# Top-2 stage of a four-part transformer step: rows gathered four slots ahead, b2 as one product with the combine matrix, routing ahead of the weight splits

## The chip, the core and the metric

The kernel runs on one core of a Trainium2 chip. Its engines are TensorE (PE; its weight loads are shown as PEld), VectorE (DVE), ScalarE (ACT), GpSimd (POOL) and SyncE (SP), which here issues DMAs. Each engine runs its own instructions in order and waits on semaphores for the others. The metric is the device time of one execution in microseconds (us).

## What is computed

Four residual parts follow one another on x of 4 x 256 rows of 256 (1024 tokens): a feed-forward part with experts chosen by token id, a routed one with 16 experts, an attention with 16 heads, and at the end a Top-2 mixture of 8 experts, which the change is about:

```python
x = x + _L0_xattn_ref(_layernorm(x), itok, ctx, ctx, ctx)
x = x + _L0_ffn_ref(_layernorm(x), ...)
x = x + _L1_xattn_ref(_layernorm(x), ctx, ...)
x = x + _L1_ffn_ref(_layernorm(x), gate_w, gate_b, w1, b1, w2, b2)

def _L1_ffn_ref(...):            # E = 8 experts, K = 2, D = 256, F = 1024
    gate_probs = softmax(x @ gate_w + gate_b)
    weights, selected = top_k(gate_probs, 2)
    weights = weights / sum(weights)
    comb = zeros((n, E)).at[arange(n)[:, None], selected].set(weights)
    h = gelu(einsum('nd,edf->enf', x, w1) + b1[:, None, :])
    expert_out = einsum('enf,efd->end', h, w2) + b2[:, None, :]
    out = einsum('ne,end->nd', comb, expert_out)
```

## The kernel before

Rows stand in 8 tiles of 128 tokens. Every float32 operand of a product is split into a high part (ACT, a copy to fp32r) and a low part (DVE, the difference), and a product is three matmuls (`product`, L85: high x low, low x high, high x high).

The last stage is `top2_ffn` (L1445). Its first half is the routing. `Norm` normalizes x: the first four tiles within the last steps of attention (`step`, L1357: moments at step 5, normalization at 7), the other four at the start of this stage (L1875, L1878). SP stores the normalized rows h to DRAM (`store_h`, L1429). PE computes the logits (L1700, L1703), ACT copies them (L1641), PE transposes them (L1706), DVE picks the two best of each token (`choose`, L1770), and `weights`, `places` and `row_map` give each of the 2048 picks a place in one of 15 slots of 256 rows: 8 slots, one per expert, and 7 for experts that have more rows than one slot holds (`SLOTS`, L49). A row of a slot is found by products of 0/1 matrices (L1721): for every slot row, the token and the weight's high and low part. In ACT's queue the splits of the first two weight pieces stand ahead of the logits' copies (L1637, L1638).

The second half is a loop over the 15 slots, four units (pairs of 128-wide chunks of F) each, 60 units. POOL gathers a slot's 256 rows by two indirect DMAs from DRAM (`gather`, L1554) into a ring of two, PE turns them (`turn`, L1658, L1664) one slot ahead of use, at the first unit of the slot before (L1732), then `up` and `down` make 24 matmuls a unit of 256 columns each. ACT applies gelu with the expert's b1 as bias (L1621); DVE ends a slot with `add` (L1759): y = row weight x the product + weighted b2. POOL multiplies the weighted b2 ahead (`weigh_b2`, L1564) and adds y onto the output in DRAM by two indirect DMAs (`scatter`, L1574), each slot's after the one before has landed. POOL's queue in the loop is

```python
for i in range(SLOTS):
    weigh_b2(i)
    if i + 2 < SLOTS:
        gather(i + 2)
    scatter(i)
```

SP (L1526) stores x to the output, then loads each expert's weights in four pieces of 512 KB into a ring of eight, and after the first piece of a slot its b1 and b2 (132 KB, broadcast over the partitions), which waits until the slot two before has used its own. A weight piece is split four units ahead of use.

Of the kernel before, what the change touches and what calls it, by code (L numbers as in the profile page):

```python
# [13 lines left out]
F32 = mybir.dt.float32  # L14
# [83 lines left out]
class Norm:  # L98
# [18 lines left out]
    def vector_moments(self, v, half):  # L117
        tiles = range(HT * half, HT * half + HT)
        for t in tiles:
            v.bn_stats(self.stats[:, t, :], self.x[:, t, :]).then_inc(self.moments_done, 1)  # L120
        for t in tiles:
            v.wait_ge(self.moments_done, HT * half + t + 1)
            v.bn_aggr(self.moments[:, t, :], self.stats[:, t, :]).then_inc(self.moments_done, 1)

# [684 lines left out]
def attention(nc, banks, x, hT, ctxT, ident, dram, weights, norm, next_norm, next_start):  # L809
# [26 lines left out]
    with ExitStack() as ctx:  # L836
# [90 lines left out]
        def _(p):  # L927
# [36 lines left out]
            next_start.split(p)  # L964

# [269 lines left out]
        def _(v):  # L1235
# [121 lines left out]
            def step(g, b, n, kv):  # L1357
# [11 lines left out]
                if is_step(g, n, 10):  # L1369
                    next_norm.vector_lo(v, 0)  # L1370
                if n == 0:
                    if lies(g - 1):
                        oT_lo(g - 1, 0)
                    if b == 2 and lies(g + 2):
                        split_lo(kv + 1, 1)
# [28 lines left out]
class Top2Start:  # L1404


    def __init__(self, sb, sem, dram, h_rows):
# [5 lines left out]
        self.ones16 = sb("d_ones_bf16", [P, P], BF16)  # L1413
        self.small_loaded = sem("d_small_loaded")
# [7 lines left out]
                      (self.tables[:], dram["tables"], self.small_loaded)]  # L1422
# [12 lines left out]
    def split(self, p):  # L1435
# [3 lines left out]
        p.wait_ge(self.small_loaded, 32)  # L1439
# [5 lines left out]
def top2_ffn(nc, banks, x, hT, ident, dram, out, start, norm):  # L1445
# [13 lines left out]
    EXTRA = CHUNKS + D  # L1459
    LEAD = PAIRS  # L1460
    PICKS = TILES * KDTOP
    ROWS = 2 * SLOTS
    with ExitStack() as ctx:
# [7 lines left out]
        extra = sb("d_b1_b2", [P, 2, EXTRA], F32)  # L1471
        rows = sb("d_rows", [P, 2, 2, D], F32)
# [3 lines left out]
        wb2 = sb("d_weighted_b2", [P, 2, 2, D], F32)  # L1476
# [14 lines left out]
        values = sb("d_values", [P, PICKS, 3], F32)  # L1491
# [9 lines left out]
        tile_values = sb("d_tile_values", [P, PICKS, 3, ROWS], F32R)  # L1501
# [10 lines left out]
        names = """logitsT_done logitsT_copied logits_done gap_ready second_ready hit_ready counts_done  # L1512
            counts_copied rank_done placed rowmap_done gather_ready scatter_ready weight_ready
            slots_ready out_set w_hi w_lo turned hs_hi hs_lo up_done gelu_ready aT_hi aT_lo down_done
            wb2_ready y_ready scattered"""
# [3 lines left out]
        extra_loaded = [sem(f"d_extra_loaded{i}") for i in range(2)]  # L1519
        gathered = [sem(f"d_gathered{i}") for i in range(2)]  # L1520
# [4 lines left out]
        @block.sync  # L1525
        def _(sp):  # L1526
            start.store_h(sp, norm, 1)
            sp.dma_start(out[0:B * S].rearrange("(t p) d -> p t d", p=P), x[:]).then_inc(s["out_set"], 16)
            for i in range(SLOTS):
                if i < ED:  # L1530
                    one = dram["wd"][i]
                else:
                    if i == ED:
                        sp.wait_ge(s["slots_ready"], 1)
                    expert = sp.value_load(slot_expert[0:1, i - ED:i - ED + 1], min_val=0, max_val=ED - 1)
                    one = dram["wd"][bass.ds(expert, 1)].rearrange("a p n -> (a p) n")
                for j in range(PAIRS):
                    q = i * PAIRS + j
                    if q >= RING:
                        sp.wait_ge(s["w_lo"], q - RING + 1)  # L1540
                    sp.dma_start(raw[:, q % RING], one[:, j * PIECE:(j + 1) * PIECE])\
                        .then_inc(raw_loaded[q % RING], 16)
                    if j == 0:
                        if i >= 2:
                            sp.wait_ge(s["gelu_ready"], (i - 1) * CHUNKS)
                            sp.wait_ge(s["wb2_ready"], 2 * (i - 1))
                        sp.dma_start(extra[:, i % 2], one[:, PAIRS * PIECE:]).then_inc(extra_loaded[i % 2], 16)
            sp.wait_ge(s["scattered"], 32 * SLOTS)

        @block.gpsimd  # L1550
        def _(p):
            norm.gpsimd(p, 1)

            def gather(i):  # L1554

                if i >= 2:
                    p.wait_ge(s["turned"], i - 1)
                for t in range(2):
                    p.indirect_dma_start(  # L1559
                        out=rows[:, i % 2, t, :], out_offset=None, in_=start.h_rows,  # L1560
                        in_offset=bass.IndirectOffsetOnAxis(ap=gather_index[:, 2 * i + t:2 * i + t + 1], axis=0),
                    ).then_inc(gathered[i % 2], 16)

            def weigh_b2(i):  # L1564

                p.wait_ge(extra_loaded[i % 2], 16 * (i // 2 + 1))
                if i >= 2:
                    p.wait_ge(s["y_ready"], 2 * (i - 1))
                for t in range(2):
                    p.tensor_scalar(wb2[:, i % 2, t, :], extra[:, i % 2, CHUNKS:],  # L1570
                                    row_weight[:, 2 * i + t:2 * i + t + 1], None,
                                    ALU.mult).then_inc(s["wb2_ready"], 1)
# [15 lines left out]
            gather(0)  # L1588
            gather(1)
            p.wait_ge(s["weight_ready"], 1)  # L1590
            p.wait_ge(s["scatter_ready"], 1)
            p.wait_ge(s["out_set"], 16)
            for i in range(SLOTS):
                weigh_b2(i)
                if i + 2 < SLOTS:
                    gather(i + 2)
                scatter(i)
# [10 lines left out]
        def _(act):  # L1608
# [4 lines left out]
            def unit(q):  # L1613
                i, j, ring = q // PAIRS, q % PAIRS, q % 3
                if j == 0:
                    act.wait_ge(extra_loaded[i % 2], 16 * (i // 2 + 1))
                for c in range(2):
                    act.wait_ge(s["up_done"], q + 1)
                    if q >= 3:
# [3 lines left out]
                                   bias=extra[:, i % 2, 2 * j + c:2 * j + c + 1]).then_inc(s["gelu_ready"], 1)  # L1623
# [11 lines left out]

            norm.scalar_hi(act, 1)
            split_w(0)  # L1637
            split_w(1)  # L1638
            for half in range(2):
                act.wait_ge(s["logitsT_done"], half + 1)  # L1640
                act.activation(logitsT[:, half], banks[4 + half][0:ED, :], ACT.Copy).then_inc(s["logitsT_copied"], 1)  # L1641
            act.wait_ge(s["gap_ready"], 1)
            act.activation(second[:], gap[:], ACT.Exp).then_inc(s["second_ready"], 1)
            act.wait_ge(s["counts_done"], 1)
            act.activation(counts16[:], banks[7][:, 0:P], ACT.Copy).then_inc(s["counts_copied"], 1)
# [11 lines left out]
        def _(pe):  # L1657
            def turn(i):  # L1658
                pe.wait_ge(gathered[i % 2], 32 * (i // 2 + 1))
                if i >= 2:  # L1660
                    pe.wait_ge(s["hs_lo"], i - 1)
                for k in range(KD):
                    for t in range(2):
                        ins = pe.transpose(banks[6 + i % 2][:, (k * 2 + t) * P:(k * 2 + t + 1) * P],  # L1664
                                           rows[:, i % 2, t, k * P:(k + 1) * P], ident[:])
                ins.then_inc(s["turned"], 1)

            def up(q):
# [5 lines left out]
                if q >= 4:  # L1674
                    pe.wait_ge(s["gelu_ready"], 2 * (q - 3))
                for c in range(2):
# [7 lines left out]
            def down(q):  # L1684
                i, j = q // PAIRS, q % PAIRS
                pe.wait_ge(s["aT_lo"], q + 1)
                if j == 0 and i >= 2:
                    pe.wait_ge(s["y_ready"], 2 * (i - 1))
# [8 lines left out]

            pe.wait_ge(s["gw_lo"], 1)
            norm.wait_half(pe, 0)
            logits_transposed(pe, banks[4][0:ED, :], hT, gw, ED, 0).then_inc(s["logitsT_done"], 1)  # L1700
            norm.tensor(pe, 1)
            norm.wait_half(pe, 1)
            logits_transposed(pe, banks[5][0:ED, :], hT, gw, ED, 1).then_inc(s["logitsT_done"], 1)  # L1703
            for t in range(TILES):
                pe.wait_ge(s["logitsT_copied"], t // HT + 1)
                ins = pe.transpose(banks[6][:, t * ED:t * ED + ED],  # L1706
                                   logitsT[:, t // HT, t % HT * P:t % HT * P + P], ident[0:ED, 0:ED])
            ins.then_inc(s["logits_done"], 1)

            pe.wait_ge(start.constants_ready, 3)  # L1710
            pe.wait_ge(s["hit_ready"], 1)
            hits = hit16[:].rearrange("p i e -> p (i e)")
            pe.matmul(banks[7][:, 0:P], hits, start.ones16[:], start=True, stop=True).then_inc(s["counts_done"], 1)
# [3 lines left out]
                      skip_group_check=True).then_inc(s["rank_done"], 1)  # L1717
            for u in range(PICKS):
                if u % (PICKS // 2) == 0:
                    pe.wait_ge(s["placed"], 2 * u // PICKS + 1)  # L1720
                ins = pe.matmul(banks[1][:, 0:3 * ROWS], row_hit[:, u, :],  # L1721
                                tile_values[:, u].rearrange("p v r -> p (v r)"),
                                start=u == 0, stop=u == PICKS - 1)
            ins.then_inc(s["rowmap_done"], 1)
# [14 lines left out]
        def _(v):  # L1739
# [19 lines left out]
            def add(i):  # L1759

                v.wait_ge(s["down_done"], (i + 1) * PAIRS)
                v.wait_ge(s["wb2_ready"], 2 * (i + 1))
                if i >= 2:
                    v.wait_ge(s["scattered"], 32 * (i - 1))
                for t in range(2):
                    v.scalar_tensor_tensor(y[:, i % 2, t, :], Y[i % 2][:, t * D:(t + 1) * D],  # L1766
                                           row_weight[:, 2 * i + t:2 * i + t + 1], wb2[:, i % 2, t, :],
                                           ALU.mult, ALU.add).then_inc(s["y_ready"], 1)

            def choose():  # L1770

                v.wait_ge(s["logits_done"], 1)
                own.tick(v.tensor_tensor(logits[:], banks[6][:, 0:TILES * ED].rearrange("p (t e) -> p t e", e=ED),
                                         gate[:, None, KD * ED:].to_broadcast([P, TILES, ED]), ALU.add))
                own.settle(v)
                for t in range(TILES):
                    own.tick(v.max(best[:, t, :], logits[:, t, :]))
                own.settle(v)
                v.tensor_tensor(gap[:], best[:, :, 1], best[:, :, 0], ALU.subtract).then_inc(s["gap_ready"], 1)
# [223 lines left out]
```

## Time and profile before

| | us |
|---|---|
| median of 3 runs (lowest, highest) | 983.34 (979.13, 986.8) |
| the profiled execution | 986.78 |
| its span in the profile | 985.0 |
| PE, DVE, ACT, POOL busy | 827.5, 746.0, 534.6, 394.9 |
| end of attention, where the last stage's first statistics start | 707.0 |
| first matmul of slot 0 | 746.8 |

The profile shows one execution. Rows name line, engine, operation, and what is written from what is read; "x4" is a count; what stands in brackets is the idle time before and who ended it. PEclk is the share of full clock that TensorE was granted. In the chain of waits each row is start, duration, and what the end of the kernel waited for.

### The profile page before, as it was taken

How to read it: one execution, taken by the hardware profiler on the slowest of the kernel's cores; microseconds unless marked ns; L12 is line 12 of the kernel's file. 1: busy time of each engine (PE TensorE's matmuls, PEld its weight loads, DVE VectorE, ACT ScalarE, POOL GpSimd, SP SyncE). 2: the span in 40 equal slices, each digit the busy share in tenths (PEclk: the TensorE clock that was granted, in tenths of full speed). 3: DMA queues.
4: the chain of work that ended last, by engine and by line, in shares of the span. 5: the costliest groups of instructions: out<-in, count | busy, mean ns of one | idle time of the engine just before them, and what ended most of it. 6: DMA issues, size and time to landing. Idle time of an engine off the chain costs nothing. (4 is left out here: it accounts for less than half of the span.)

```text
span 985.0 us, 16517 instructions
## 1 busy us (share of the span) xinstructions
PE 827.5 (84%) x5143; PEld 711.1 (72%) x5143; DVE 746.0 (76%) x1575; ACT 534.6 (54%) x1076; POOL 394.9 (40%) x432
## 2 busy tenths in 40 slices
PE   3998999997679899988989899999737779777976
PEld 2776788886567778777767777776527779777975
DVE  5774988888979988989879888887655667545753
ACT  2114222231368776777667777777425557545752
POOL 3001222223545544555445544550103654557444
PEclk9898999997889999999999999999957899878979
DMA  5000111101000100000001000000162664657552
GB/s 204 1 1 33 32 48 48 48 33 43 1 1 23 43 1 1 15 13 40 2 1 35 0 0 1 1 1 1 41 249 66 192 208 135 205 136 210 143 165 28
DMA packets 24347, 60.31 MB, mean 61 GB/s; under 512 B 3344, under 2 KB 11792, under 8 KB 23760
## 3 DMA queue, kind: packets, MB, share of 16 engines
q1 hardware_dynamic: 18224, 50.51, 14.8%
q0 software_dynamic: 5760, 7.87, 5.2%
q10 hardware_dynamic: 288, 1.05, 0.3%
q8 instruction: 32, 0.52, 0.2%
q14 instruction: 43, 0.35, 0.1%
HBM read 53.39 MB, written 6.03 MB: 60 GB/s over the span
## 5 line engine op out<-in xcount | busy, mean ns | idle before, releaser
L1031 ACT ACTIVATE PT_hi<-bank 128x384 fp32r<-128x384 f32 (+1 forms) x128 | 70.3, 549 | 82.8 <-PE bank L1140 82.7
L1024 ACT ACTIVATE probs<-probs,exp_rtotal 128x384 f32<-128x384 f32 (+1 forms) x128 | 85.9, 671 | 27.5 <-DVE exp_rtotal L1316 25.5
L1298 DVE TENSOR_REDUCE negmax<-bank 128x1 f32<-128x384 f32 (+1 forms) x128 | 78.8, 616 | 26.2 <-PE bank L1131 23.2
L1580 POOL DMA_INDIRECT out_x<-d_y_rows,d_scatter_index x30 | 52.4, 1746 | 105.4 <-DVE d_y_rows L1766 100.8
L1017 ACT ACTIVATE probs<-bank,exp_bias,r 128x384 f32<-128x384 f32 (+1 forms) x128 | 92.4, 722 | 3.9 <-issue 2.2
L1309 DVE TENSOR_TENSOR PT_lo<-bank,PT_hi 128x384 fp32r<-128x384 f32 (+1 forms) x128 | 78.9, 617 | 17.1 <-ACT PT_hi L1031 14.5
L946 POOL TENSOR_TENSOR r<-means,c_minus_half 128x6 f32<-128x6 f32 x32 | 46.0, 1436 | 102.1 <-DVE means L1260 102.1
L1746 DVE TENSOR_TENSOR d_w_lo<-d_w_raw,d_w_hi 128x1024 fp32r<-128x1024 f32 x60 | 74.1, 1237 | 16.1 <-ACT d_w_hi L1611 15.4
L1140 PE MATMUL bank<-ident,probs 128*128 128x128 f32 x448 | 72.5, 279 | 12.5 <-ACT probs L1024 12.1
L937 POOL TENSOR_TENSOR squares<-q_rows 128x512 f32<-128x512 f32 x32 | 34.2, 1069 | 100.1 <-ACT kv_rows L987 98.9
L88 PE MATMUL bank<-d_hT_of_slot_hi,d_w_lo 128*128 128x256 f32 x240 | 72.8, 303 | 1.5 <-DVE d_hT_of_slot_lo L1756 1.5
L89 PE MATMUL bank<-d_hT_of_slot_lo,d_w_hi 128*128 128x256 f32 x240 | 70.9, 295 | 0.0
L90 PE MATMUL bank<-d_hT_of_slot_hi,d_w_hi 128*128 128x256 f32 x240 | 70.8, 295 | 0.0
L1140 PEld LDWEIGHTS bank<-ident,probs 128*128 128x128 f32 x448 | 52.3, 142 | 24.9 <-ACT probs L1024 17.9
L1621 ACT ACTIVATE d_gelu<-bank,d_b_b 128x256 f32<-128x256 f32 x120 | 50.5, 472 | 36.5 <-PE bank L90 36.5
L88 PE MATMUL bank<-d_w_hi,d_aT_lo 128*128 128x256 f32 x240 | 68.4, 285 | 0.0
L89 PE MATMUL bank<-d_w_lo,d_aT_hi 128*128 128x256 f32 x240 | 68.0, 284 | 0.0
L90 PE MATMUL bank<-d_w_hi,d_aT_hi 128*128 128x256 f32 x240 | 67.8, 282 | 0.0
L1751 DVE TENSOR_TENSOR d_aT_lo<-d_gelu,d_aT_hi 128x512 fp32r<-128x512 f32 x60 | 41.7, 696 | 31.8 <-ACT d_aT_hi L1627 31.8
L88 PE MATMUL bank<-kT_hi,qT_lo 128*128 128x384 f32 (+1 forms) x128 | 56.3, 440 | 9.5 <-ACT probs L1017 9.4
L691 DVE SCALAR_TENSOR_TENSOR x<-bank,b_comb_of_expert,x 128x256 f32<-128x256 f32 x136 | 56.3, 477 | 3.2 <-PE bank L90 1.3
L88 PE MATMUL bank<-hT_hi,b_w_lo 128*128 128x512 f32 x136 | 55.4, 407 | 3.7 <-PEq L241 2.8
(254 smaller groups left out, 2928.6 us busy)
## 6 DMA issues: line engine op xcount, KB each, us to landing
d_w_raw<-in_wd SPq DMA_DIRECT2D x60, 512.0 KB, 5.9
b_w_raw<-in_wb SPq DMA_DIRECT2D x17, 384.0 KB, 3.0
c_w_raw<-in_wqkv SPq DMA_DIRECT2D x4, 1024.0 KB, 4.9
c_wo_raw<-in_wo SPq DMA_DIRECT2D x4, 512.0 KB, 4.1
d_b_b<-in_wd SPq DMA_DIRECT2D x15, 132.0 KB, 2.1
ctxT_raw<-in_ctxT ACTq DMA_DIRECT2D x2, 512.0 KB, 6.8
x<-in_x SPq DMA_DIRECT2D x2, 512.0 KB, 6.9
h_rows<-h SPq DMA_DIRECT2D x2, 512.0 KB, 3.0
```

The source lines that it names most:

```text
L88: pe.matmul(out, ll, rh, start=first, stop=False, skip_group_check=shared)
L89: pe.matmul(out, lh, rl, start=False, stop=False, skip_group_check=shared)
L90: return pe.matmul(out, lh, rh, start=False, stop=last, skip_group_check=shared)
L691: v.scalar_tensor_tensor(x[:, t, :], y, mine[:, slot, t:t + 1], x[:, t, :], ALU.mult, ALU.add).then_inc(added, 1)
L1017: act.activation(probs[:, slot, 0:keys], banks[slot][:, 0:keys], ACT.Exp, bias=bias[:, slot:slot + 1], scale=r[:, b % 4, n % 2, n // 2:n / ...
L1024: act.activation(probs[:, slot, 0:keys], probs[:, slot, 0:keys], ACT.Copy, scale=rtotal[:, slot:slot + 1]).then_inc(s["probs_ready"], 1)
L1031: act.activation(PT[0][:, n // 4, 0:kt, n // 2 % 2, j * P:j * P + P], banks[2 + j][:, 0:kt * P].rearrange("p (k n) -> p k n", k=kt), ACT.C ...
L1140: ins = pe.transpose(banks[2 + j][:, k * P:k * P + P], probs[:, j, k * P:k * P + P], ident[:])
L1298: v.tensor_reduce(negmax[:, slot:slot + 1], banks[slot][:, 0:keys], AX_X, ALU.max, negate=True).then_inc(s["negmax_done"], 1)
L1309: v.tensor_tensor(PT[1][at], banks[2 + j][:, 0:kt * P].rearrange("p (k n) -> p k n", k=kt), f32(PT[0][at]), ALU.subtract).then_inc(s["pT_l ...
L1580: p.indirect_dma_start(out=out, in_=y[:, i % 2, t, :], in_offset=None, compute_op=ALU.add, out_offset=bass.IndirectOffsetOnAxis(ap=scatter ...
L1746: v.tensor_tensor(w[1][:, q % RING], raw[:, q % RING], f32(w[0][:, q % RING]), ALU.subtract).then_inc(s["w_lo"], 1)
```

## The change

- *Gathers four slots ahead.* The ring of gathered rows has four slots (`AHEAD`); four gathers are issued at the start, then gather(i + 4) before scatter(i).
- *b2 once.* `weigh_b2`, its tile and its loads are gone. A combine matrix (token x expert, the weights) is built on DVE, transposed on PE, copied by ACT, and multiplied by b2 (8 x 256, float32, not split) in eight products; DVE adds the results to x, and x is stored to the output after that. `add` only scales.
- *b1 once.* The eight experts' b1 are loaded with the stage's small tensors during attention, the seven further slots' by seven small DMAs once their experts are known.
- *Routing reordered.* Tiles 4 and 5 are normalized as a pair of their own, with statistics in attention's last steps. Logits are copied, transposed and chosen by halves, and ACT's and DVE's weight splits stand behind. The row map has a token product of its own; the weights' product comes behind it. A gelu of one column stands ahead on ACT, which loads the table. SP loads the first four pieces ahead of the store of h.

```diff
@@ Norm, attention
+    def vector_moments_of_pair(self, v, pair):
+        tiles = range(HT + 2 * pair, HT + 2 * pair + 2)
+        for t in tiles:
+            v.bn_stats(self.stats[:, t, :], self.x[:, t, :]).then_inc(self.moments_done, 1)
...
+            next_norm.gpsimd_of_pair(p, 0)
...
+                if is_step(g, n, 11):
+                    v.wait_ge(s["out_added"], GROUPS - 1)
+                    next_norm.vector_moments_of_pair(v, 0)
@@ Top2Start: loads during attention
+                      (self.b1[:], dram["b1"].rearrange("e p c -> p e c"), self.small_loaded),
+                      (self.b2[:], dram["b2"], self.small_loaded)]
@@ top2_ffn
+    AHEAD = 4
-        rows = sb("d_rows", [P, 2, 2, D], F32)
+        rows = sb("d_rows", [P, AHEAD, 2, D], F32)
@@ SP
+            for q in range(PAIRS):
+                piece(q, dram["wd"][0])
             start.store_h(sp, norm, 1)
+            for q in range(PAIRS, 3 * PAIRS):
+                piece(q, dram["wd"][q // PAIRS])
+            sp.wait_ge(s["b2_added"], 4)
             sp.dma_start(out[0:B * S].rearrange("(t p) d -> p t d", p=P), x[:]).then_inc(s["out_set"], 16)
...
+            for q in range(3 * PAIRS, ED * PAIRS):
+                piece(q, dram["wd"][q // PAIRS])
+            sp.wait_ge(s["slots_ready"], 1)
+            experts = [sp.value_load(slot_expert[0:1, i:i + 1], min_val=0, max_val=ED - 1) for i in range(SLOTS - ED)]
...
-                    if j == 0:
-                        if i >= 2:
-                            sp.wait_ge(s["gelu_ready"], (i - 1) * CHUNKS)
-                            sp.wait_ge(s["wb2_ready"], 2 * (i - 1))
-                        sp.dma_start(extra[:, i % 2], one[:, PAIRS * PIECE:]).then_inc(extra_loaded[i % 2], 16)
@@ POOL
-            gather(0)
-            gather(1)
-            p.wait_ge(s["weight_ready"], 1)
+            for i in range(AHEAD):
+                gather(i)
             p.wait_ge(s["scatter_ready"], 1)
             p.wait_ge(s["out_set"], 16)
             for i in range(SLOTS):
-                weigh_b2(i)
-                if i + 2 < SLOTS:
-                    gather(i + 2)
+                if i + AHEAD < SLOTS:
+                    gather(i + AHEAD)
                 scatter(i)
@@ ACT
+            copy_logitsT(0)
             norm.scalar_hi(act, 1)
+            copy_logitsT(1)
...
+            act.activation(warm[:], ident[:, 0:1], ACT.Gelu_apprx_tanh)
             split_w(0)
             split_w(1)
+            act.wait_ge(s["route_matmuls"], routed["combineT"])
             for half in range(2):
+                act.activation(logitsT[:, half], banks[6 + half][0:ED, :], ACT.Copy).then_inc(s["combineT_copied"], 1)
             split_w(2)
             split_w(3)
@@ PE: row map, then
+            for t in range(TILES):
+                ins = pe.transpose(banks[6 + t // HT][0:ED, t % HT * P:t % HT * P + P], combine[:, t, :], ident[:])
...
+            for u in range(PICKS):
+                ins = pe.matmul(banks[0][:, 0:2 * ROWS], row_hit[:, u, :],
+                                tile_weight[:, u].rearrange("p v r -> p (v r)"),
+                                start=u == 0, stop=u == PICKS - 1)
...
+                ins = pe.matmul(banks[2 + t // 2][:, t % 2 * D:t % 2 * D + D],
+                                logitsT[:, t // HT, t % HT * P:t % HT * P + P], start.b2[:],
+                                start=t % 2 == 0, stop=t % 2 == 1, skip_group_check=True)
...
             turn(0)
@@ DVE
+                    v.tensor_scalar(y[:, i % 2, t, :], Y[i % 2][:, t * D:(t + 1) * D],
+                                    row_weight[:, 2 * i + t:2 * i + t + 1], None, ALU.mult).then_inc(s["y_ready"], 1)
...
+                v.tensor_tensor(x[:, 2 * i:2 * i + 2, :], x[:, 2 * i:2 * i + 2, :],
+                                banks[2 + i][:].rearrange("p (t d) -> p t d", t=2), ALU.add).then_inc(s["b2_added"], 1)
...
+            norm.vector_normalize_pair(v, 0)
+            norm.vector_normalize_pair(v, 1)
             norm.vector_lo(v, 1)
+            choose(0)
+            choose(1)
+            weights()
+            places()
+            combined()
+            row_tokens()
+            place_weights()
             w_lo(0)
             w_lo(1)
-            choose()
-            weights()
-            places()
-            row_map()
+            row_weights()
+            for i in range(4):
+                add_b2(i)
             w_lo(2)
             w_lo(3)
             turn_lo(0)
```

## Rows read from the trace of the kernel before

**Rows 1.** Busy time by stage: stretch, length, five engines, granted clock, DMA share, GB/s.

```profile
600.00:690.00 90.00, 82.79 (x514) 66.75 (x514) 75.93 (x176) 68.58 (x154) 34.30 (x46) 0.98 0.00 1
736.00:746.80 10.80, 3.03 (x12) 2.48 (x13) 4.18 (x11) 0.60 (x1) 6.76 (x6) 0.50 0.16 49
764.37:975.15 210.78, 171.32 (x1365) 169.93 (x1364) 128.24 (x161) 122.56 (x213) 116.29 (x80) 0.89 0.59 163
826.97:838.59 11.62, 10.79 (x93) 10.59 (x91) 9.68 (x14) 8.89 (x16) 10.09 (x6) 1.00 0.50 123
```

**Rows 2.** Waits, 746 to 985: who for whom, us in total, times, longest.

```profile
PE bank L1664 <- DMA d_rows<-h_rows,d_gather_index: 39.4, 6, 7.5
```

**Rows 3.** Chain of waits, from y of slot 4 to the rows of slot 7.

```profile
826.18 0.89 DVE d_y_rows L1766 x2
...
827.33 1.83 POOL out_x L1580
...
831.04 2.28 POOL d_weighted_b L1570 x2
...
834.57 1.39 POOL d_rows L1559
...
836.27 6.83 DMA d_rows<-h_rows,d_gather_index
```

**Rows 4.** Timeline of DVE: y of slots 0, 5, 13 and 14.

```profile
764.37 0.48 DVE L1766 SCALAR_TENSOR_TENSOR d_y_rows<-bank,d_row_weight,d_weighted_b 128x256 f32<-128x256 f32 x1
...
837.80 0.48 DVE L1766 SCALAR_TENSOR_TENSOR d_y_rows<-bank,d_row_weight,d_weighted_b 128x256 f32<-128x256 f32 x1 [0.44 <-PE bank L90]
...
966.87 0.48 DVE L1766 SCALAR_TENSOR_TENSOR d_y_rows<-bank,d_row_weight,d_weighted_b 128x256 f32<-128x256 f32 x1 [1.63 <-PE bank L90]
...
975.15 0.48 DVE L1766 SCALAR_TENSOR_TENSOR d_y_rows<-bank,d_row_weight,d_weighted_b 128x256 f32<-128x256 f32 x1 [1.85 <-PE bank L90]
```

**Rows 5.** Chain of waits: one of slot 0's first matmuls,.

```profile
747.37 0.21 PE bank L89
```

**Rows 6.** DMA landings of the gathers (L1559) first, of the scatters (L1580) second.

```profile
DMA to landing us min/median/max: 2.7/4.1/8.9
DMA to landing us min/median/max: 3.7/4.1/7.4
```

**Rows 7.** Chain of waits from the end of attention to slot 0's first matmul.

```profile
707.02 1.41 DVE ln_stats L120 x4
...
710.38 1.40 DVE h L144 x4
...
715.28 6.34 DMA d_w_raw<-in_wd
...
722.70 0.48 ACT gate_logitsT L1641
723.23 1.08 PE bank L1706 x8
...
725.45 1.11 DVE d_index L1781 x8
...
731.68 0.92 DVE d_tile_values L1845
...
735.98 1.95 PE bank L1721 x8
...
744.20 1.13 PE bank L1664 x4
...
745.98 0.70 DVE d_hT_of_slot_lo L1756
...
746.82 0.55 PE bank L88
```

**Rows 8.** Timeline of PE: the last product of the logits' second half.

```profile
716.34 0.63 PE L90 MATMUL bank<-hT_hi,gate_split_hi 128*8 128x512 f32 x1
```

**Rows 9.** Groups by line, 700 to 760: the low part of a weight piece.

```profile
L1746 DVE TENSOR_TENSOR d_w_lo<-d_w_raw,d_w_hi 128x1024 fp32r<-128x1024 f32 x7 | 8.5, 1222 | 8.1 <-ACT d_w_hi L1611 7.9
```

## The prediction and its working

> **What bounds the kernel now.** I read three views in this order: busy time by stage, the waits of the last stage, and the chain of waits. In the stage table the reader is to see that the 15-slot loop of the Top-2 stage, from the first y (764.37) to the last (975.15), has TensorE (PE) at 171 of 211 us and its granted clock at 0.89 only, while one stretch inside it has 10.79 of 11.62 us and a clock of 1.00 [rows 1]. So the loop has stretches that PE bounds and stretches where PE stands idle and then restarts on the low clock level. The waits say what PE stands for: six waits of its slot transposes (L1664) for the gathered rows, 39.4 us together [rows 2]. The chain shows how a gather gets late: y of slot 4 is ready at 826.18, POOL then issues the scatter of that slot (827.33), multiplies b2 for the next slot (831.04), issues the gather of slot 7 (834.57), and the rows land 6.83 us after 836.27, which is when PE can go on [rows 3]. POOL runs its queue in order, so a gather that is due one and a half slots later sits behind a scatter that waits for y. This repeats on every second slot.
>
> From y(0) to y(13) it is 966.87 - 764.37 = 202.5 us, 15.58 per slot; from y(4) to y(5), a slot whose gather was in time, it is 837.80 - 826.18 = 11.62 [rows 3, 4]. That interval holds a whole slot of PE: 96 matmuls and the four transposes of one turn, at clock 1.00, PE 93% busy, VectorE (DVE) 9.68 and ScalarE (ACT) 8.89 us [rows 1]. Of the 13 x (15.58 - 11.62) = 51.4 us excess, 39.4 are the waits themselves and the other 12 are matmuls at the low level after them: each takes 0.21 us of the chain there [rows 5], and 11.62/100 = 0.116 or less in the undisturbed slot.
>
> **The loop after the change.** The loop of POOL becomes: gather(i+4), scatter(i). gather(i+4) still stands behind scatter(i-1), so it is issued some 5 us after y(i-1), but turn(i+4) comes more than three slots later, 35 us or more. The longest landing of a gather in this trace is 8.9 us [rows 6]. The wait of rows 2 goes to nothing, and with it the low clock. What is late next is PE itself: 11.62 per slot. DVE and ACT keep the same work (add(i) becomes a TENSOR_SCALAR in place of a SCALAR_TENSOR_TENSOR, the same 256 columns, no gain taken), 9.68 and 8.89 of 11.62. Loop: 13 x 11.62 = 151.1 in place of 202.5, so **-51.4 us**. The last slot (8.3 us, y(13) to y(14)) and the 9.85 us behind y(14) [rows 4] stay: there PE has no turn and no next slot.
>
> weigh_b2 leaves POOL (2.28 us of the chain per slot [rows 3]) and its loads leave SP's queue, where piece loads had stood behind them; both were on the way to the gather, so their gain is already in the 51.4. The seven expert indices are read on SP in one go, behind piece 31; a piece is split eight units (8 x 2.9 = 23 us) after its buffer comes free, so a few us of SP hide there, and I take nothing.
>
> **The front: from the end of attention to the first matmul of slot 0 (707.0 to 746.82).** Part by part, in the chain's rows [rows 7]:
> - Norm by pairs. Two tiles' statistics move into the last steps of attention, and their normalization falls into POOL's power; on the path half of the 1.41 us of statistics (and of a small aggregate) and half of the 1.40 of normalization go: 1.45 us. The moved statistics cost DVE half of the 1.41 and of the aggregates, 0.9 us, in attention's last steps; DVE waits there for PE's last products (it works 75.93 of 90 us against PE's 82.79 [rows 1]), so nothing is taken; without that cover it would be 0.9 us.
> - Routing ahead of the weight splits. Today the second half's logits end at 716.34 + 0.63 = 716.97 [rows 8], but their copy starts at 722.70, since ACT stands in order behind the split of a weight piece that lands 6.34 us after 715.28. After: the logits end 1.45 earlier, at 715.5, and the copy follows: 722.70 - 715.5 = 7.2 us, the 1.45 among them. Half of the eight tiles' transposes (1.08) and choices (index 1.11, and the maxima) come earlier still: 0.5 + 0.8.
> - One token product of 480 columns (0.6 at the rate of the 720) in place of two of 720 (0.92 [rows 7] each, less their overlap): 1.1.
>
> So the row map ends at 737.93 - 9.65 = 728.3, and the first gathers are issued 9.65 us earlier.
>
> Then some is given back. Behind the row map DVE writes the token rows and the weight product (1.75 us; 960 columns at the rate of the 720); PE does 16 more row-map products (2 x 1.95 = 3.9), then eight b2 products of 256 columns, each pair followed by a DVE add of 512 columns (0.70, as the 512 columns of turn_lo take [rows 7]), and behind the last add stand two weight splits (2 x 1.22 [rows 9]) and turn_lo(0) (0.70 and a hand-over of 0.14 [rows 7]). In order, this is what up(0) waits for, not the gather. The price of a float32 product is not in the trace. Bounds: at the low level a split product of 256 columns takes 0.21 us [rows 5], eight make 1.7, and then DVE's own queue decides and up(0) starts at 740.6; from above 0.63, what a 512-column one took there [rows 8], 5.0 in all, and up(0) at 743.0. I take the transposes, the nearest row with float32 operands: 1.13 us for 4 x 128 columns [rows 7], 0.56 per product, 4.45 in all. Sum: 728.3 + 1.75 + 3.9 + 4.45 + 0.75 + 2.45 + 0.85 = 742.45, against 746.82: **-4.4 us** (between -3.8 and -6.2).
>
> The Trainium skill (FP8 and Floating Point Precision, TensorE Precision Notes) speaks against this part: a true float32 product takes four passes through the array. That would make an estimate of 4 x 0.21 x 8 = 6.8 us for the b2 products, up(0) at 744.8 and a front that gains 2.0 us; no run here shows it.
>
> Slot 0's rows are in at 744.20, 6.27 us behind the row map [rows 7]; after, at 734.5. This gather now meets two weight pieces that start as soon as their buffers are split: with the longest landing, 8.9, in place of the median 4.1 [rows 6], it is 739.3. PE reaches the turn at 738.5 and turn_lo(0) waits for DVE till 741.6, so this is hidden; if the b2 products cost only 1.7 it shows by a microsecond. On SP four piece loads now stand ahead of the store of h, whose first reader is the gather at 729; SP had nothing to do until h was there. out_x is stored after the last add, at about 740, and must land before the first scatter at 760; 1 MB, hidden. The table load moved ahead on ACT is taken as nothing: PE worked on without a gap while ACT loaded it (up(0), up(1), up(2) and then down(0) follow one another).
>
> Slot 0 keeps its 17.55 us from up(0) to y(0): 24 matmuls start at the low level in either kernel.
>
> **Sum.** 51.4 + 4.4 = 55.8. The profiled execution took 986.78 us (span 985.0); the median of the runs shown is 983.34, 0.35% less. 986.78 - 55.8 = 931.0, and from the median 927.5. I predict **930 us**. Its own range: from below, front 6.2, the loop 0.3 us a slot shorter (PE's 10.79 of 11.62 leave that [rows 1]) 55.3, low-level starts saved in slot 0 2.3, together 63.8: 921. From above: the loop at clock 0.98, as attention's last 90 us had it [rows 1], instead of 1.00 makes 3 us, 0.4 us more per slot from waits for weights 5, a b2 product at 0.63 0.6: 939.
>
> **Rivals.**
> - *POOL's scatter ring becomes the bound* (faster, but less). scatter(i) waits for scatter(i-1) to have landed, and gather(i+4) is issued between the two. From the rows: 3.7 us for both scatters (827.33 to 831.04), 2 x 1.70 = 3.4 for the gathers (834.57 to 836.27 is one), 4.1 us of landing in the median and 7.4 at most [rows 3, 6]. With landing beside the gathers this is some 8 us a slot, all in a row 11.2, at worst 14.5. Against it: 11.62 is above all but the worst. At 13 us it would give 13 x 1.4 = 18 more: 948. The DMA engines themselves don't bind: 0.59 of 210.8 us is 124 us of work [rows 1], 8.9 per slot.
> - *The change does not do what it says*: PE still waits for gathers, and only the front counts: 979. For that a gather would have to be late by three slots; the rows speak against it.
> - *Slower: the clock.* If PE, fed densely, were held at its low level (1.2 GHz, granted 0.50 as in 736 to 746.80 [rows 1]) the slot would be 96 x 0.21 + 1.1 = 21.3 us, 13 x (21.3 - 15.58) = +74, and the time 1053. It decides from the point where the mean slot passes 15.58 + 4.4/13 = 15.9, a mean granted clock under 0.79. Against it: 1.00 in the dense slot and 0.98 over 90 us of dense attention [rows 1].
>
> The Trainium skill (TensorE: Matmul & The Clock Gate, Why this matters for your kernels) has the opposite as its rule: the array falls to the lower clock when gaps stand between bursts, and keeps the upper one when fed without them. The trace agrees: 0.50 behind the long waits, 1.00 in the slot without one. By it the loop comes out at the 11.62 above.
>
> **Chances.** Forecast 0.82, scatter ring or another new wait in the loop 0.10, no effect beyond the front or something that eats the gain 0.04, slower 0.04. For "faster" by over 1% (1% is about what a measurement of this kernel can tell from no change) this makes 0.92, same 0.04, slower 0.04. The range takes the forecast's 921 to 939, a little on its low side for a better first slot and on its high side the near half of the ring's case: 914 to 946.
>
> **What would show it.** Waits of the slot transposes for d_rows near nothing; y to y 11.6 us on every slot, clock 1.00 there; row map ending near 728; eight b2 products of some 0.56 us each, the last add at 739; up(0) near 742. The prediction is wrong if y to y is above 12.2, if up(0) starts later than 747, or if scatters wait for earlier scatters.

## The result, and the profile after

The kernel after takes 928.61 us (median of four executions; 924.77 to 933.9) against 981.83 us of the kernel before beside it: ratio 0.9456, 95% interval 0.9389 to 0.9523. The profiled execution took 933.9 us, its span 931.8, against 985.0: -53.2.

Busy time by stage of the kernel after (columns as in [rows 1]): attention's end, the stretch ahead of slot 0, and the loop from y(0) to y(13).

```profile
600.00:690.00 90.00, 83.35 (x520) 67.45 (x518) 76.75 (x177) 68.42 (x154) 34.31 (x46) 0.98 0.00 1
729.00:740.00 11.00, 11.00 (x35) 8.60 (x33) 4.97 (x8) 3.07 (x4) 8.77 (x8) 0.50 0.56 180
760.98:913.53 152.55, 152.55 (x1302) 152.55 (x1301) 123.61 (x155) 119.02 (x208) 66.99 (x46) 1.00 0.75 193
```

In the loop TensorE is busy without a gap, at clock 1.00, where [rows 1] have 171 of 211 us at 0.89 (there up to y(14)). The timeline of VectorE has y of slots 0, 1, 13 and 14:

```profile
760.98 0.87 DVE L1824 TENSOR_SCALAR d_y_rows<-bank,d_row_weight 128x256 f32<-128x256 f32 x2 [0.53 <-PE bank L90]
772.73 0.87 DVE L1824 TENSOR_SCALAR d_y_rows<-bank,d_row_weight 128x256 f32<-128x256 f32 x2 [0.53 <-PE bank L90]
...
913.53 0.88 DVE L1824 TENSOR_SCALAR d_y_rows<-bank,d_row_weight 128x256 f32<-128x256 f32 x2 [2.03 <-PE bank L90]
922.01 0.88 DVE L1824 TENSOR_SCALAR d_y_rows<-bank,d_row_weight 128x256 f32<-128x256 f32 x2 [2.01 <-PE bank L90]
```

152.55 us for 13 slots, 11.73 each, in place of 15.58 [rows 4]. Of the waits from 740 to 935, the one of [rows 2] is gone; these two show what POOL does instead. It stands at its scatters until y is there, and at gather(4) until x is stored, and nobody waits for it:

```profile
POOL out_x L1609 <- DVE d_y_rows L1824: 87.9, 15, 8.2
...
POOL d_rows L1598 <- DMA out_x<-x: 12.2, 1, 12.2
```

The chain of waits from the logits to slot 0's first matmul, to be read against [rows 7]: the copy of the second half's logits, the token row map (L1764), the combine matrix turned (L1769), the weight row map (L1773), the b2 products (L1779), the last add, two weight splits, the low part of the turned rows, up(0).

```profile
714.64 0.60 ACT gate_logitsT L1666
...
724.05 3.59 PE bank L1764 x16
727.64 1.71 PE bank L1769 x8
729.35 3.58 PE bank L1773 x16
732.93 7.13 PE bank L1779 x16
...
740.08 0.69 DVE x L1830
740.77 2.27 DVE d_w_lo L1805 x2
743.04 0.61 DVE d_hT_of_slot_lo L1815
743.66 0.14 issue
743.79 0.55 PE bank L88
```

Where the 53.2 went: attention ended 0.56 later in this execution (first product of the stage's logits at 707.73, before 707.17; over all runs of the next section that start lies between 698.66 and 707.73, so nothing follows from the 0.56); from there to y(0) it is 53.25 us in place of 57.20, -3.95 (up(0) -3.59, slot 0 -0.36); the loop -49.95; last slot +0.20; behind y(14) -0.06. Together -53.2.

### The profile page after: what moved, and what is told of

The parts are those of the page before. It is cut to its first block and busy times, and to the rows that moved or that the text cites. A ratio compares the mean times of both kernels' runs of the same rounds, so it can differ in the third digit from the quotient of the medians.

```text
span 931.8 us, 16551 instructions
## 1 busy us (share of the span) xinstructions
PE 827.5 (89%) x5183; PEld 710.9 (76%) x5183; DVE 748.7 (80%) x1584; ACT 534.5 (57%) x1079; POOL 352.4 (38%) x404
## 5 line engine op out<-in xcount | busy, mean ns | idle before, releaser
L88 PE MATMUL bank<-d_hT_of_slot_hi,d_w_lo 128*128 128x256 f32 x240 | 69.7, 290 | 2.7 <-DVE d_hT_of_slot_lo L1815 2.7
L89 PE MATMUL bank<-d_hT_of_slot_lo,d_w_hi 128*128 128x256 f32 x240 | 68.6, 286 | 0.0
L90 PE MATMUL bank<-d_hT_of_slot_hi,d_w_hi 128*128 128x256 f32 x240 | 68.4, 285 | 0.0
L89 PE MATMUL bank<-hT_lo,b_w_hi 128*128 128x512 f32 x136 | 54.8, 403 | 0.0
```

The costliest lines, as they stand in the source:

```text
L88: pe.matmul(out, ll, rh, start=first, stop=False, skip_group_check=shared)
L89: pe.matmul(out, lh, rl, start=False, stop=False, skip_group_check=shared)
L90: return pe.matmul(out, lh, rh, start=False, stop=last, skip_group_check=shared)
```

## Experiments

Executions of one kernel differ by some 9 us (in run 2 by 12), so the runs are compared by their own traces. The two profiled executions of after differ by 4.6 us in their spans and by 4.61 in the start of the first logits product of the stage, so their difference lies ahead of this stage. Times below count from that product; "loop" is y(0) to y(13). The last column is the median, or the one execution of runs 3 to 9, which by itself tells no two kernels apart.

| kernel | row map ends | up(0) | y(0) | loop | time, us |
|---|---|---|---|---|---|
| before | 30.76 | 39.65 | 57.20 | 202.50 | 981.83 |
| after | 19.91 | 36.06 | 53.25 | 152.55 | 928.61 |
| 1, four ahead alone | 30.74 | 39.62 | 57.14 | 151.20 | 935.03 |
| 2, after, two ahead | 19.85 | 36.00 | 53.22 | 159.28 | 938.92 |
| 3, after, three ahead | 19.94 | 36.08 | 53.20 | 152.56 | 932.37 |
| 10, two lines exchanged | 31.51 | 40.41 | 57.94 | 164.28 | 948.47 |
| 5, splits ahead | 21.32 | 37.47 | 54.10 | 152.64 | 927.89 |
| 6, and loads late | 26.16 | 42.31 | 59.83 | 152.57 | 937.2 |
| 9, loads late alone | 19.96 | 36.11 | 53.00 | 152.56 | 925.93 |
| 7, b2 products left out | 19.94 | 31.09 | 47.37 | 152.57 | 926.16 |
| 8, b2 products rounded | 19.98 | 31.59 | 49.01 | 152.56 | 925.07 |
| 11, b2 products in gaps | 20.00 | 32.35 | 50.63 | 152.58 | 928.42 |
| 12, after again | 19.92 | 36.07 | 53.24 | 152.57 | 929.25 |

### What frees the loop: distance, or b2 out of the way

**Run 1.** The kernel before with four buffers and four slots of distance, b2 untouched.

```diff
-            gather(0)
-            gather(1)
+            for i in range(AHEAD):
+                gather(i)
...
-                if i + 2 < SLOTS:
-                    gather(i + 2)
+                if i + AHEAD < SLOTS:
+                    gather(i + AHEAD)
```

> The kernel before with one part of the change alone: four buffers for gathered rows and gathers issued four slots ahead. The b2 products by POOL, their loads, the routing order and the front stay as before (three semaphores are merged into one to make room). Theory (the order of POOL's queue was the whole loss, and distance alone cures it): no waits of the slot transposes for d_rows, y to y 11.6 to 11.8 us, loop from y(0) to y(13) 151 to 154 us in place of 202.5, front unchanged, time 983 - 50 = 931 to 936 us. Rival (the loop needs weigh_b2 and the b1/b2 loads gone from POOL, SP and DVE as well): y to y 12.2 us or more, time 940 us or more.

Measured: ratio to before 0.951 (0.9473 to 0.9548). Busy time in the loop, and the only wait of TensorE there:

```profile
764.15:915.35 151.20, 150.20 (x1297) 150.00 (x1297) 124.53 (x156) 118.74 (x207) 113.59 (x72) 1.00 0.79 222
```

```profile
PE bank L88 <- DVE d_aT_lo L1752: 1.0, 1, 1.0
```

Distance alone gives the whole gain of the loop (-51.3), with POOL as busy as before (113.59 of 151.20). The theory holds.

**Run 2.** The other half: b2 out of the loop, distance two.

```diff
-    AHEAD = 4
+    AHEAD = 2
```

> The kernel after with AHEAD = 2: b2 stays out of the loop, gathers go back to two slots ahead. Theory: gather(i+2) is issued behind scatter(i-1), some 5 us after y(i-1), two issues take 2.5 and the landing 5 to 8.6, so the rows are in 12.5 to 16 us after y(i-1), while the transposes of slot i+2 come 11.7 after it and gate y(i+1), one slot of 11.7 later: two slots take 24.5 to 28 us, plus some low clock, y to y 12.3 to 14.5 on average, time 937 to 965 us. Rival (taking weigh_b2 out of POOL is enough, the distance is spare): y to y 11.7, time within 2 us of 929.

Measured: ratio 0.9567 (0.9523 to 0.9612), 12.25 us a slot, just under the 12.3 to 14.5 of the theory and far from the rival's 11.7. Waits of TensorE in the loop, and its busy time:

```profile
PE bank L1699 <- DMA d_rows<-h_rows,d_gather_index: 5.6, 4, 2.2
```

```profile
751.88:911.16 159.28, 153.65 (x1302) 152.84 (x1301) 124.17 (x155) 119.01 (x208) 74.30 (x50) 1.00 0.72 188
```

Taking b2 out of the loop (weigh_b2 out of POOL's queue, its loads out of SP's) gives 43.2 of the loop's 50 us by itself. So the two parts cure the same lateness, and their gains don't add: 51.3 and 43.2 alone, 49.95 together.

**Run 3.** The same line with 3.

> The kernel after with AHEAD = 3. Theory: the gather then has one slot more, 23 us for the 12.5 to 16 that it takes, so no wait of the transposes for d_rows and y to y 11.7 as with four; time within 3 us of 929. Rival (landings vary so much under the load of the DMA engines that three is too short in some slots): waits for d_rows of over 1 us in some slots, time over 935.

Measured: loop 152.56, and no wait of the transposes for d_rows. The fourth buffer buys nothing here.

**Run 10.** The kernel before with two lines of POOL's loop exchanged.

```diff
-                weigh_b2(i)
                 if i + 2 < SLOTS:
                     gather(i + 2)
+                weigh_b2(i)
```

> The kernel before with two lines of GpSimd's loop exchanged: gather(i+2) ahead of weigh_b2(i). Two buffers of rows and all b2 work stay. Theory (only the order in GpSimd's queue counts, and the 3.5 us of weigh_b2 ahead of the gather were most of the lateness; the run with b2 out of the loop and two slots ahead has 12.25 us a slot): y to y 12.2 to 13 us, loop y(0) to y(13) 159 to 169 us in place of 202.5, time 940 to 951 us. Rival (weigh_b2 behind the gather only moves the delay, as its load and its wait for y hold back the scatter): y to y 14.5 or more, time 970 or more.

Measured: ratio 0.9644 (0.9596 to 0.9692), 12.64 us a slot. Waits of TensorE from y(0) on:

```profile
PE bank L1664 <- DMA d_rows<-h_rows,d_gather_index: 6.3, 4, 3.3
PE bank L88 <- DVE d_aT_lo L1751: 4.0, 5, 1.5
```

Exchanging two lines takes 38 of the loop's 50 us. That shows the step of the prediction on which all rests: the gather was late because of what stood ahead of it in POOL's queue [rows 3].

### What bounds the loop now

**Run 4.** Two of three matmuls in each product of the loop: a function beside `product` leaves out the low part of the right operand, and the up and down projections use it.

```diff
+def two_of_product(pe, out, left, right, first=True, last=True, shared=False):
...
+    pe.matmul(out, ll, rh, start=first, stop=False, skip_group_check=shared)
     return pe.matmul(out, lh, rh, start=False, stop=last, skip_group_check=shared)
...
-                        ins = product(pe, banks[q % 4][:, c * 2 * P:(c + 1) * 2 * P],
+                        ins = two_of_product(pe, banks[q % 4][:, c * 2 * P:(c + 1) * 2 * P],
...
-                        ins = product(pe, Y[i % 2][:, t * D:(t + 1) * D],
+                        ins = two_of_product(pe, Y[i % 2][:, t * D:(t + 1) * D],
```

> The kernel after with two of the three matmuls of each product in the up and down projections of the Top-2 stage (the low part of the right operand is left out of the sums): a third of TensorE's work in the loop is gone, every other engine's work and every transfer stays. Theory (TensorE bounds the loop of after): a slot falls to what the next resource needs, VectorE at 9.6 and the DMA engines at 0.81 x 11.75 = 9.5 us, so y to y 9.6 to 10.8 us. Rival (a chain over VectorE, ScalarE or the transfers sets the pace, with TensorE merely full): y to y stays above 11.4 us.

Measured: y(0) at 752.13, y(13) at 876.70: 9.58 us a slot; time 900.81 us. Busy time in the loop, then waits of POOL, TensorE and VectorE from 752 to 890, the last slot with them:

```profile
752.13:876.70 124.57, 111.77 (x877) 105.71 (x877) 118.25 (x156) 114.98 (x209) 85.72 (x44) 0.99 0.83 237
```

```profile
POOL out_x L1616 <- DVE d_y_rows L1831: 24.5, 8, 5.1
...
PE bank L96 <- DVE d_aT_lo L1817: 13.2, 25, 2.6
POOL out_x L1616 <- DMA out_x<-d_y_rows,d_scatter_index: 11.4, 5, 3.1
DVE d_y_rows L1831 <- DMA out_x<-d_y_rows,d_scatter_index: 8.2, 6, 2.3
```

TensorE bounds the loop of after. With a third of its work gone TensorE waits for VectorE's low parts (13.2 us), and VectorE is busy for 118.25 of 124.57. The rival of the scatter ring shows up too: scatters wait for scatters (11.4 us), and y for them (8.2). So that rival was a real mechanism; it bites at 9.58 us a slot and does not at 11.7. How much of the 9.58 it sets beside VectorE is not shown.

### The front

**Runs 5, 6 and 9.** Three parts of the routing order, put back.

```diff
             norm.scalar_hi(act, 1)
+            split_w(0)
+            split_w(1)
             copy_logitsT(1)
...
+            start.store_h(sp, norm, 1)
             for q in range(PAIRS):
                 piece(q, dram["wd"][0])
-            start.store_h(sp, norm, 1)
```

Run 5 has the first hunk (and w_lo(0), w_lo(1) ahead of choose(0) on VectorE), run 9 the second, run 6 all.

> The kernel after with the first two weight splits put back ahead of the copy of the second half's logits on ScalarE, and their low parts ahead of the choice of experts on VectorE. The early issue of the four weight loads on SyncE stays. All times count from the first logits product of the stage (in the kernel after: copy of the second half 6.91 us, end of the token row map 19.9, first product of up(0) 36.1). Theory A, the prediction's (the order of ScalarE was worth 5.75 us): copy at 12.7, row map at 25.7. Theory B (in the kernel after the weights are in by then, so the splits cost only their own 2 x 1.1 us of ScalarE and 2 x 1.2 of VectorE): copy at 7 to 9, row map at 20 to 22.5, up(0) at 36 to 38.5.

> As the run with the splits ahead, and SyncE's store of h ahead of the four weight loads as well, as in the kernel before. Both theories: the splits then wait for loads that are issued some 4 us later and land 4.7 to 6 us after that, copy of the second half at 11 to 13 us from the first logits product, row map at 24 to 26, up(0) at 40 to 42. If theory A of that run holds, this one adds nothing to it; if B holds, the whole 4 to 6 us come in here.

> The kernel after with SyncE's store of h put back ahead of the four weight loads, and ScalarE's order left as changed (the splits stand behind the copies). Runs before showed: splits put back ahead, loads early, row map at 21.3 us from the first logits product; both put back 26.2; the kernel after 19.9. Theory (the two reorderings cover for each other: either one keeps the load's landing off the copy of the logits): row map at 19.9 to 20.5, up(0) at 36.1 to 36.7. Rival (the late loads are then late for the splits behind the copies, and these for TensorE): up(0) at 37.5 or later.

Measured: row map 1.41 later than after in run 5, 6.25 in run 6 (0.2 above the range expected, as is up(0) by 0.3), 0.05 in run 9. The chain of run 6 has the load of before [rows 7] again:

```profile
708.24 6.45 DMA d_w_raw<-in_wd
714.72 1.07 ACT d_w_hi L1638
715.80 1.23 DVE d_w_lo L1805
```

Theory B holds, and so does "either one covers". Of the 6.25 us (5.75 by the prediction) 4.84 were the wait for a transfer's landing in front of a copy, and 1.41 the splits' own work there. Issuing the loads ahead of the store of h takes the 4.84 away, moving the splits behind the copies takes all.

**Run 7.** The b2 products and adds left out, so the output lacks the b2 terms and the store of x waits for no add.

```diff
-            for t in range(TILES):
-                pe.wait_ge(s["combineT_copied"], t // HT + 1)
-                ins = pe.matmul(banks[2 + t // 2][:, t % 2 * D:t % 2 * D + D],
...
-            for i in range(4):
-                add_b2(i)
```

> The kernel after without the eight b2 products and the four adds of their result to x: the output lacks the b2 terms. Theory: the products (7.13 us on TensorE) and what stands behind them on VectorE (0.69, 2.27) are what up(0) waits for. Without them the transposes of slot 0 wait for their gathered rows, which land some 27 to 29 us from the first logits product, and up(0) follows at 29.9 to 31.7 us in place of 36.1: 4.4 to 6.2 us earlier. Rival (the gathers or the weight splits bind as well, so that the b2 products are nearly hidden): less than 2 us earlier.

Measured: up(0) 4.97 earlier, y(0) 5.88. The chain now runs over the gather, which the b2 products had covered:

```profile
729.11 5.43 DMA d_rows<-h_rows,d_gather_index
...
734.67 1.10 PE bank L1698 x4
735.80 0.61 ACT d_hT_of_slot_hi L1660
736.43 0.70 DVE d_hT_of_slot_lo L1805
...
737.26 0.55 PE bank L88
```

**Run 8.** The price by itself: the same eight products, operands in the rounded format.

```diff
+        p.tensor_copy(self.b2_r[:], self.b2[:]).then_inc(self.constants_ready, 1)
...
-                                logitsT[:, t // HT, t % HT * P:t % HT * P + P], start.b2[:],
+                                combineT[:, t // HT, t % HT * P:t % HT * P + P], start.b2_r[:],
```

> The kernel after with both operands of the eight b2 products in the rounded float32 format of the other products (GpSimd rounds b2 ahead, ScalarE writes the transposed combine matrix in that format), so the b2 terms are rounded. Same shapes, same number of products. Theory (the 7.13 us are the price of the plain float32 format, four passes at the low level's 0.21 us and some): 8 x 0.21 to 0.25 = 1.7 to 2.0 us for the eight, one instruction each, and up(0) at 31.3 to 32.5 us from the first logits product in place of 36.1, VectorE's queue being late next. Rival (the price is in the shape, 8 rows into a new bank each, or in the hand-overs from ScalarE): the eight still take over 5 us.

Measured, timeline of TensorE of after and then of run 8, eight products each:

```profile
732.86 7.19 PE L1779 MATMUL bank<-d_b,gate_logitsT 8*128 8x256 f32 x16
```

```profile
728.38 2.07 PE L1782 MATMUL bank<-d_b_rounded,d_combineT 8*128 8x256 f32 x8
```

Two instructions of 0.45 for each product in plain float32, one of 0.26 for a rounded one: the price is in the format. up(0) came 4.47 earlier. Behind that VectorE's own queue (four adds, two splits) is late, as the lower bound of the prediction had it.

**Runs 11 and 12.** The same float32 products, put where TensorE waits.

```diff
+            for t in range(4):
+                b2_of(t)
             turn(0)
+            b2_of(4)
+            b2_of(5)
             up(0)
             up(1)
+            b2_of(6)
+            b2_of(7)
...
             w_lo(2)
             w_lo(3)
+            add_b2(0)
+            add_b2(1)
             turn_lo(0)
+            add_b2(2)
+            add_b2(3)
```

> The kernel after with the b2 products moved into stretches where TensorE waits: four stand ahead of the transposes of slot 0 (which wait there for gathered rows), two between the transposes and up(0) (which waits for the copies of the turned rows), two behind up(1). VectorE splits weights 2 and 3 ahead of the adds, and adds the first two results ahead of the low part of the turned rows. Same products in plain float32. Expected, from the run without b2 products (transposes at 28.5 us from the first logits product, up(0) at 31.1, y(0) at 47.4): transposes at 28.8, up(0) at 31.8, y(0) at 49.0 to 49.9 in place of 53.25, so 3.3 to 4.2 us under the kernel after, the loop unchanged. Rival (the two products behind up(1) stop the array's rise to its upper clock level, or the adds hold back VectorE): less than 1.5 us.

> The kernel after itself, on the same chip and beside the same runs of the kernel before as the run with the b2 products in the gaps, to compare the two: both theories 926 to 931 us, y(0) at 53.2 us from the first logits product.

The chain of run 11:

```profile
733.91 1.11 PE bank L1699 x4
735.03 2.00 PE bank L1737 x4
737.03 0.51 PE bank L88
...
742.28 1.06 PE bank L1737 x4
```

up(0) comes 3.72 and y(0) 2.61 earlier than in run 12, short of the 3.3 to 4.2 that the theory gave for y(0) and above the rival's 1.5: the pair between the transposes and up(0) takes 2.00, where the copies needed some 1.5, and the pair behind up(1) takes 1.06. The times don't tell the two kernels apart: ratios 0.9471 (0.9439 to 0.9502) and 0.947 (0.9429 to 0.9511). So a gain of 2.6 us is seen in the stage of one trace each, and a faster kernel is not shown.

## Why the prediction came out, step by step

- **Loop.** Predicted -51.4 at 11.62 a slot; measured -49.95 at 11.73. That late gathers were the cause is shown by runs 1, 2 and 10. The rule of the Trainium skill that the array keeps its upper clock when it is fed without gaps (TensorE: Matmul & The Clock Gate, Why this matters for your kernels) agrees with the loop: 1.00 over 152.55 us. That b2's work was "on the way to the gather, so their gain is already in the 51.4" is right as well: alone it was worth 43.2.
- **The 1.4 us missing in the loop.** All kernels with the changed code have 152.55 to 152.64 (two ahead and run 4 aside), the kernel before with four ahead 151.20. In the steady part the matmuls follow each other 1.4% slower (117.34 us for 1002 of them against 114.93 for 995), at clock 1.00 in both. It is not the distance (in run 2 the slots without a wait take 11.69 to 11.77 as well) and not the b2 products (run 7: 152.57). The cause stays open.
- **The range's lower end.** It took TensorE as 93% busy in the undisturbed slot and so 0.3 us a slot as possible gain. That stretch of [rows 1] starts 0.79 behind y(4) and reaches into the next wait. From y(4) to y(5) itself TensorE had no gap to give back:

```profile
826.18:837.80 11.62, 11.58 (x100) 11.38 (x98) 9.68 (x13) 9.21 (x17) 9.69 (x6) 1.00 0.49 120
```

- **Row map.** Predicted at 728.3, came at 727.64, although attention ended 0.56 later: 10.85 earlier in the stage, for 9.65 (its terms add to 9.6). The 5.75 for the routing ahead of the splits was put down to ScalarE's order alone. The size was about right (6.25 in run 6), and run 5 shows that SyncE's order alone does most of the same (4.84). The 1.2 more came from elsewhere: the second half's logits ended 2.91 earlier in the stage, for 1.45, and 1.15 of the 2.91 is the clock, which the sum left out there. Their six products took 1.57 us at clock 1.00, and 2.72 at 0.50 in the kernel before (first line after, second before):

```profile
713.05:714.62 1.57, 1.55 (x6) 0.44 (x6) 1.47 (x15) 0.00 (x0) 0.00 (x0) 1.00 0.94 253
714.20:717.00 2.80, 2.72 (x6) 0.64 (x6) 0.00 (x0) 0.00 (x0) 0.00 (x0) 0.50 1.02 315
```

- **b2 products: the step that missed.** They were taken at 0.56 each, 4.45 in all, with 0.63 as upper bound, from the transposes. They took 0.89 each, 7.13, above that bound too. Run 8 shows the format as the cause: 0.89 is 3.4 times the 0.26 of a rounded product. The four passes of the Trainium skill (FP8 and Floating Point Precision, TensorE Precision Notes) gave the estimate of 6.8 beside the sum, and the 7.13 measured comes near it. A transpose with float32 operands was no measure for a product with them. That the front as a whole is off by only 0.8 is luck: the row map, early by a clock level that the sum did not have, hid some 1.2 of this 2.7.
- **up(0).** Predicted 742.45, came at 743.79; -3.59 in the stage for -4.4, outside the -3.8 to -6.2. From the row map on it took 16.15 in place of 14.15: the products 2.7 more, the weight row map 0.3 less (3.58 for 3.9), splits and hand-overs the rest. Behind the row map TensorE's eight transposes (1.71) were on the path, not VectorE's 1.75; the sum doesn't notice.
- **Covers.** Slot 0's gather was hidden behind the b2 products, as said; run 7 shows it without them. The store of x held gather(4) for 12.2 us and nobody waited. Slot 0 kept 17.19 of 17.55; its matmuls at the low level are 21 in the kernel before and 23 after, for the 24 said.
- **Rivals.** The scatter ring didn't bind (in the loop, scatters waited for y alone); run 4 shows where it would. No gather was late, and the clock didn't fall. The turning point of the clock's rival, a mean granted clock of 0.79, is a mean over the work; as the profile takes it, over time, 15.9 us a slot would be an estimated 0.70 (44% of the work at 21.3 us a slot, the rest at 11.62).

In all the sum had the loop 1.45 too short and the front 0.8; with attention 0.56 later and the last slot 0.2 longer, less 0.4 in slot 0 and behind y(14), the span is 2.6 over the 985.0 - 55.8 = 929.2 of the sum.

What the parts were worth: distance is the whole loop. With distance four, b2 out of the loop gained nothing there (151.20 with it inside), and its products cost 5.9 us up to y(0) (run 7). By these numbers four ahead and the routing order, with b2 left to POOL, might be the better kernel; it was not tried, so this is not shown.

## What to carry to other kernels

Where an engine works its queue in order, add up what stands ahead of an issue and compare it with when the consumer needs it; two cures of one lateness don't add, so price each alone, and try the exchange of two lines first (38 of 50 us here). Price a product by a row with its own operand format, and a small one ahead of the first big stage like any other link of the chain. When a wait goes, look at which engine has no gap left: here that is TensorE, 152.55 of 152.55 us.

## What the runs showed of the hardware

- TensorE busy 11.00 of 11.00 us (row maps, transposes, b2 products; 729 to 740 above) had a granted clock of 0.50. Behind a wait of 2.7 us slot 0's first 23 matmuls then still followed each other at 0.21 us. In run 11 they stand right behind float32 products, without a wait, and 22 are at that level. The rule of the Trainium skill that is cited for the loop above (TensorE: Matmul & The Clock Gate, Why this matters for your kernels) would let one expect the upper level in a stretch without a gap; here the measurement decides.
- In run 2, waits of up to 2.2 us in the loop left the clock at 1.00: 5.6 us of waits cost 6.7. In the kernel before 39.4 us, six waits of up to 7.5 [rows 2], cost 51, and the granted clock was 0.89.
- A product of 8 rows by 256 columns at the low level: 0.89 us in plain float32, as two instructions, and 0.26 rounded, as one.
